# Two transformer blocks on eight cores: the first transfers regrouped, the rest held back, and a new list of steps

## The chip, the cores and the metric

The kernel runs on the 8 cores of one Trainium2 chip. Two cores share one batch element and each delivers 128 of its 256 tokens; no core talks to another. The metric is the device time in microseconds (us) of the slowest core, so a change must help the core that ends last. A difference under about 2% is counted as no difference.

## The reference

`x` is 4 x 256 x 128, the context 4 x 64 x 96. Two blocks follow each other, each with self attention, cross attention and a feed-forward part:

```
# block 0: 16 heads of 8
h = layernorm(x);  x = x + mha(h, h)             # phase sa0
h = layernorm(x);  x = x + mha(h, context)       # phase ca0
h = layernorm(x);  x = x + gelu(h @ w1.T + b1) @ w2.T + b2    # phase ff0
# block 1: 16 heads of 64
x = attn(ln(x), ln(x)) + x                       # phase sa1
x = attn(ln(x), context) + x                     # phase ca1
h = ln(x) @ Wp + bp; a, gate = split(h); x = (a * gelu(gate)) @ Wf + bf + x   # phase ff1
```

Every matrix is float32. All weights and biases are inputs, so each core must load 7 MB.

## The kernel before

Everything lives in SBUF; nothing is tiled but the tokens (two tiles of 128). The program has one long list of **steps**, the text `ORDER` (L87 to L96). A step is a token such as `q0` (query projection of `sa0`), `b0` (scores that give the row maxima), `c0` and `e0` (scores again, then the maxima taken off), `pv0` (probabilities times values), `ln`, `nm`, `T` (layernorm statistics, normalised rows `z`, their transpose to `h`). Each of TensorE (PE), ScalarE (ACT) and VectorE (DVE) walks the same list and issues only its own part of a step, in that order. GpSimd (POOL) has its own fixed order. The engines meet through semaphores, so a token's place sets what every one of the three engines has to finish before it: an engine never passes over a piece that waits. Tokens under `pre:` are work on weights or context alone: `ck0`, `ck1`, `cv1` (keys and values of the context), `qk` (the product of the query and key weights of `sa1`, two pieces), `g1` and `vw` (the like for `ca1`), and `hot`, two matmuls of 256 columns on zeros whose result nobody reads.

Results of TensorE go to 8 PSUM banks used in turn (`Ring`, 7 from the step `w2` of `ff0` on). A step waits until its bank was emptied by the last reader (`bank_taken`) and tells that it is full (`bank_full`).

What the prediction speaks of, by phase:

- **Start.** SP issues `x`, `wq0`, `wv0`, the context (`ct` twice, `kv0`), `rows`, `wb`, `kv1`, `wc`, `wd` (L305 to L315); ACT issues `vec` and `wk0` (L668, L669). PE does 9 matmuls on zeros (L344), then the two transposes of `sa0` (L352), `bd` (L363), `q0` and `k0` (L358), which need `dense`, copies that ACT makes of `wq0` and `wk0` (L679), then `v0` (L369, needs `wv0`), then the first `b0` (L381, needs `kph`, L693).
- **sa0.** `b0` fills two banks, which DVE reduces (L867); `e0` waits for the maxima of its four banks and for ACT's exponentials (L698) of an earlier round, for lack of banks.
- **ca0.** `n0` (L501) gives rows whose maxima DVE takes (L893); `x0` (L515) turns them, ACT copies them to `augc` (L725); `s0` (L509) computes scores, `a0` (L524) adds the maxima, ACT takes exponentials (L734, four per token tile); `pvc0` (L428) for the second tile needs the last of them.
- **ff0.** `T`, then `w1` (L551) and ACT's gelus (L789), then `w2` (L562). `up` is DVE's copy of the sum into `x` (L881). `qk` is L574 on PE and L796 on ACT.
- **sa1.** `t1` (L583): ACT copies it to `th` (L799), DVE makes the rest `tl` (L943). `v1`: values, copied by ACT (L803). `r1`: scores; DVE takes maxima (L920), ACT exponentials and sums (L704), DVE a reciprocal (`n1`, L924), POOL (6 of 8) or DVE (2 of 8, L929) divides; `x1` transposes on PE (L608), DVE copies out (L933); `pv1` (L620) and `wo1` (L643) follow.

Of the kernel before, what the change touches and what calls it, by code (L numbers as in the profile page):

```python
# [27 lines left out]
P = 128  # L28
# [3 lines left out]
QT = TOK // P  # L32
# [35 lines left out]
WA_AT, WA_N = offsets({"wq0": 4 * P, "wk0": 4 * P, "wv0": P})  # L68
# [16 lines left out]


ORDER = """  # L87
pre: hot sa0: ln ln nm nm T pre: hot hot sa0: T pre: hot hot sa0: bd q0 k0 v0 v0 b0 b0 c0 b0 e0 b0 b0 pre: ck0 sa0: c0
e0 b0 pv0 b0 b0 pv0 c0 e0 c0 e0 o0 o0 pv0 pv0 o0 o0 ca0: ln ln sa0: oT oT wo0 ca0: nm sa0: wo0 pre: ck1 ca0: nm T pre:
hot ca0: T up q0c up q0c n0 n0 s0 x0 pre: hot ca0: a0 x0 pre: hot hot ca0: a0 pvc0 pre: hot hot hot ca0: pvc0 o0 o0  # L90
ff0: ln ln nm ca0: oT ff0: nm ca0: oT ff0: up ca0: wo0 wo0 pre: cv1 ff0: T up T sa1: ln pre: qk ff0: w1 w1 sa1: ln
ff0: w1 sa1: nm ff0: w1 w2 pre: qk hot sa1: nm T split T split up up t1 t1 v1 r1 r1 r1 r1 n1 n1 n1 t1 n1 t1 v1 x1 v1
v1 r1 x1 r1 n1 x1 r1 n1 x1 r1 n1 pv1 x1 pv1 n1 x1 x1 wo1 x1 pv1 pv1 wo1 ca1: ln sa1: wo1 ca1: nm sa1: wo1 pre: g1 ca1:
up T s1 s1 s1 nr s1 pre: vw ca1: pT pT pvc1 nr pT pT pvc1 pvc1 pvc1 nr pre: hot hot ca1: nr ff1: ln pre: hot ff1: nm T
pre: hot ff1: up pre: hot ff1: wp wp wp wp w2
"""  # L96


# [67 lines left out]
def build(nc, x_in, ctx_in, wa_in, wb_in, wc_in, wd_in, kv0_in, kv1_in, vec_in, rows_in, out):  # L166
# [5 lines left out]
                 pvc0=1, n0=2, x0=1, s0=4, w1=1, qk=2, t1=1, v1=1, r1=1, x1=1, pv1=1, s1=1, pT=1, wp=1)  # L172
# [4 lines left out]
    with ctx:  # L177
# [56 lines left out]
        bank = [ctx.enter_context(nc.psum_tensor(f"bank{i}", [P, BANK], F32)) for i in range(RING + 1)]  # L234
        sums = bank[RING]

        x_loaded, vec_loaded, rows_loaded = sem("x_loaded"), sem("vec_loaded"), sem("rows_loaded")
        wq0_loaded, wk0_loaded, wv0_loaded = sem("wq0_loaded"), sem("wk0_loaded"), sem("wv0_loaded")
        wb_loaded, wc_loaded, wd_loaded = sem("wb_loaded"), sem("wc_loaded"), sem("wd_loaded")
        ctx_loaded, kv1_loaded = sem("ctx_loaded"), sem("kv1_loaded")  # L240
        stored = sem("stored")
# [32 lines left out]
        def tile(t):  # L274
            return slice(t * P, (t + 1) * P)
# [26 lines left out]

        @block.sync
        def _(sp):
            sp.dma_start(x[:], x_in.rearrange("(t p) d -> p t d", p=P)).then_inc(x_loaded, 16)  # L305
            sp.dma_start(w("wq0", 0, 4 * P), wa_in[:, WA_AT["wq0"]:WA_AT["wq0"] + 4 * P]).then_inc(wq0_loaded, 16)
            sp.dma_start(w("wv0", 0, D), wa_in[:, WA_AT["wv0"]:WA_AT["wv0"] + D]).then_inc(wv0_loaded, 16)
            for twice in range(2):
                sp.dma_start(ct[:, twice, :], ctx_in).then_inc(ctx_loaded, 16)
            sp.dma_start(kv0[:], kv0_in).then_inc(ctx_loaded, 16)  # L310
            sp.dma_start(rows[:].rearrange("p a d -> p (a d)"), rows_in.partition_broadcast(P)).then_inc(rows_loaded, 16)
            sp.dma_start(wb[:], wb_in).then_inc(wb_loaded, 16)
            sp.dma_start(kv1[:].rearrange("p a n -> p (a n)"), kv1_in).then_inc(kv1_loaded, 16)
# [343 lines left out]
        def _(act):  # L657
# [8 lines left out]
                act.activation(unused[:, n:n + 1], unused[:, 4:5], func)  # L666

            act.dma_start(vec[:], vec_in).then_inc(vec_loaded, 16)  # L668
            act.dma_start(w("wk0", 0, 4 * P), wa_in[:, WA_AT["wk0"]:WA_AT["wk0"] + 4 * P]).then_inc(wk0_loaded, 16)  # L669
            act.wait_ge(half_set, 2)  # L670
            load_table(ACT.Exp, 0)
            act.wait_ge(vec_loaded, 16)
            first_head = ident.rearrange("k (g s d) -> k g s d", g=4, d=HD0)[:, :, 0:1, :]
            act.activation(every[:].rearrange("k (g s d) -> k g s d", g=4, d=HD0), first_head.broadcast_to([P, 4, NT0, HD0]), ACT.Copy).then_inc(every_set, 1)
            act.activation(identr[:], ident, ACT.Copy).then_inc(ident_set, 1)
            for a, (name, loaded) in enumerate((("wq0", wq0_loaded), ("wk0", wk0_loaded))):
                act.wait_ge(loaded, 16)
# [131 lines left out]
        def _(dve):  # L809
# [6 lines left out]
            def residual(ph, t):  # L816

                if ph == "sa0":
                    dve.wait_ge(x_loaded, 16)
                    return x[:, t, :]  # L820
                before = PHASES[PHASES.index(ph) - 1]
                if before in ("sa0", "ca0"):
                    return filled(("wo0", before, t))[0][:, 0:D]
                dve.wait_ge(sums_full, sums_nth[before])
                return sums[:, tile(t)]
# [264 lines left out]
```

## Time and profile before

| | us |
|---|---|
| median of 2 runs (99.64 to 100.31) | 99.97 |
| the profiled execution | 99.21 |
| its span, slowest core (core 4) | 97.3 |
| spans of the 8 cores | 96.2 to 97.3 |
| PE busy in the span | 86.7 (89%) |
| DVE, ACT, POOL busy | 53.9, 52.0, 32.1 |
| end of the 9 matmuls on zeros (L344), earliest and latest core | 5.3, 5.7 |

The span runs from the first to the last instruction of a core; about 1.9 us of the execution's time lie outside it. In the chain of work that ended last PE has 73%, DVE 10%, ACT 6%, POOL 4%. A row of the time line gives the start, the duration, the engine, the line, the operation with its output and input, a count, and in brackets how long the engine sat idle before it and what it waited for. The duration of a row with a count reaches from the first start to the last end.

### The profile page before, as it was taken

Reading aid. Unit: us, or ns where it says so; the run is one execution under the profiler, and the core shown is the slowest. Engines: PE = TensorE matmul, PEld = TensorE weight load, DVE = VectorE, ACT = ScalarE, POOL = GpSimd, SP = SyncE. Lnnn points to the kernel's source line nnn. Section 1 sums busy time; section 2 is a strip of 40 time slices with the busy share of each in tenths; the row PEclk is TensorE's granted clock in tenths of the full one; section 3 lists DMA queues with packets and bytes.
Section 4 is the critical chain, followed back from the end, with each engine's and each line's share of the span. In section 5 each row is a group of like instructions: output and inputs, shape, how many; then the busy total and the mean of one; then the engine's idle time right before and its main releaser. Section 6 shows DMA issues by size and latency. Waiting matters only on the chain.

```text
span 97.3 us, 2069 instructions; the slowest of 8 cores (96.2 to 97.3 us)
## 1 busy us (share of the span) xinstructions
PE 86.7 (89%) x757; PEld 70.5 (72%) x757; DVE 53.9 (55%) x151; ACT 52.0 (53%) x139; POOL 32.1 (33%) x54
## 2 busy tenths in 40 slices
PE   4997999999969997989999799999999979796880
PEld 3786767487349555839799589989889968595870
DVE  1475993960238490046504888479986066933360
ACT  2526086559620817437695465995760244875230
POOL 6122999949204300004401310590800040422100
PEclk9999999999999999589999999999999999999998
DMA  1969999999300000000000000000000000000000
GB/s 47 234 187 301 348 328 318 351 346 318 136 0 0 3 3 0 7 0 0 0 0 7 0 0 0 0 0 0 7 0 0 0 0 7 0 0 0 0 0 27
DMA packets 2056, 7.24 MB, mean 74 GB/s; under 512 B 416, under 2 KB 1152, under 8 KB 1664
## 3 DMA queue, kind: packets, MB, share of 16 engines
q1 hardware_dynamic: 1760, 6.77, 21.6%
q10 hardware_dynamic: 288, 0.36, 1.7%
q8 instruction: 6, 0.10, 0.4%
q14 instruction: 2, 0.02, 0.1%
HBM read 7.06 MB, written 0.07 MB: 73 GB/s over the span
## 4 chain that ended last, share of the span: by engine, by line
PE 73%; DVE 10%; ACT 6%; POOL 4%; issue 3%; ACTq 0%
PE bank L333 9%; PE bank L393 4%; PE bank L416 4%; PE bank L620 4%; PE bank L403 4%; PE bank L583 4%; PE bank L344 4%; PE bank L608 4%; POOL rstd L955 3%; PE bank L546 3%; PE bank L562 3%; PE bank L381 3%; PE bank L653 2%; PE bank L643 2%; PE bank L631 2%
## 5 line engine op out<-in xcount | busy, mean ns | idle before, releaser
L955 POOL TENSOR_TENSOR rstd<-ve,minus_half 128x1 f32<-128x1 f32 x10 | 5.5, 550 | 35.7 <-DVE ve L845 35.5
L867 DVE TENSOR_REDUCE mx<-bank 128x2 fp32r<-128x512 f32 x16 | 9.9, 684 | 2.3 <-PE bank L381 2.1
L698 ACT ACTIVATE probs<-bank 128x512 f32<-128x512 f32 x16 | 8.3, 604 | 4.7 <-PE bank L403 4.6
L841 DVE BATCH_NORM_STATS2 stats<-bank 128x6 f32<-128x128 f32 x8 | 2.4, 294 | 11.9 <-PE bank L562 4.6
L704 ACT ACTIVATE pn<-bank,less 128x256 f32<-128x256 f32 x16 | 7.4, 477 | 2.7 <-DVE less L920 2.7
L1015 POOL TENSOR_TENSOR pn<-pn,rden 128x512 f32<-128x512 f32 x6 | 6.1, 1040 | 6.9 <-DVE rden L924 6.9
L832 DVE RECIPROCAL rden<-bank 128x8 f32<-128x8 f32 (+1 forms) x6 | 1.3, 220 | 10.9 <-PE bank L436 10.8
L546 PE MATMUL bank<-blank 128*128 128x256 f32 x36 | 7.1, 325 | 0.0
L963 POOL TENSOR_TENSOR xb<-x,rows 128x128 f32<-128x128 f32 x9 | 4.0, 458 | 7.2 <-DVE x L881 7.1
L666 ACT ACT_TABLE_LOAD x4 | 5.1, 1283 | 1.8 <-issue 1.7
L546 PEld LDWEIGHTS bank<-blank 128*128 128x128 f32 x36 | 5.7, 215 | 0.5 <-issue 0.3
L920 DVE TENSOR_REDUCE less<-bank 128x2 f32<-128x512 f32 x8 | 5.5, 687 | 0.4 <-PE bank L333 0.2
L933 DVE COPY probs<-bank 128x512 f32<-128x512 f32 x8 | 5.4, 681 | 0.4 <-PE bank L608 0.4
L344 PE MATMUL bank<-blank 128*128 128x512 f32 x9 | 3.8, 598 | 1.5 <-DVE blank L837 1.5
L352 PE MATMUL bank<-vec,z 128*128 128x128 f32 x10 | 3.1, 314 | 2.0 <-DVE z L848 1.8
L393 PE MATMUL bank<-qf,kp 32*128 32x256 f32 x64 | 4.6, 400 | 0.4 <-issue 0.4
L333 PE MATMUL bank<-hh,th 128*128 128x256 f32 x16 | 4.8, 302 | 0.0
L403 PEld LDWEIGHTS bank<-identr,mx 128*128 128x128 f32 x32 | 4.0, 188 | 1.1 <-issue 1.0
L403 PE MATMUL bank<-identr,mx 128*128 128x256 f32 x32 | 4.8, 292 | 0.0
L608 PE MATMUL bank<-vec,pn 128*128 128x128 f32 x32 | 4.7, 276 | 0.0
L888 DVE TENSOR_SCALAR h<-bank,vec 128x128 f32<-128x128 f32 x10 | 4.1, 405 | 0.9 <-PE bank L352 0.8
L333 PE MATMUL bank<-hh,tl 128*128 128x256 f32 x16 | 4.5, 283 | 0.0
(159 smaller groups left out, 218.4 us busy)
## 6 DMA issues: line engine op xcount, KB each, us to landing
wd<-wd_in SPq DMA_DIRECT2D x1, 1792.0 KB, 20.0
kv<-kv_in SPq DMA_DIRECT2D x1, 1536.0 KB, 11.5
wc<-wc_in SPq DMA_DIRECT2D x1, 1536.0 KB, 15.5
wb<-wb_in SPq DMA_DIRECT2D x1, 704.0 KB, 7.7
rows<-rows_in SPq DMA_DIRECT2D x1, 384.0 KB, 5.0
wa<-wa_in ACTq DMA_DIRECT2D x1, 256.0 KB, 5.4
wa<-wa_in SPq DMA_DIRECT2D x1, 256.0 KB, 5.2
x<-x_in SPq DMA_DIRECT2D x1, 128.0 KB, 2.9
```

The lines of the kernel that those rows point to most:

```text
L333: ins = pe.matmul(dst, a[p], b[q], start=start and n == 0, stop=stop and n == 2)
L344: pe.matmul(sums[:], blank[:, 0:P], blank[:], start=True, stop=True)
L393: pe.matmul(ps[:, k * TOK:(k + 1) * TOK], kp[r, i, tile(k)], qf[r, :], start=k == 0, stop=False, tile_position=(R * g, 0), skip_group_chec ...
L403: ins = pe.matmul(bank[b][:].rearrange("p (k q) -> p k q", k=QT)[:, :, tile(q)], mx0[:, q, i, g:g + 1].broadcast_to([P, P]), identr[:].uns ...
L546: pe.matmul(ps[:, 0:TOK], blank[:, 0:P], blank[:, 0:TOK], start=True, stop=True)
L608: ins = pe.transpose(ps[:, tile(QT * g + t)], pn[:, i % NP, g, tile(t)], ident)
L698: act.activation(probs[:, slot_of[(*step, g)], :], ps[:], ACT.Exp, scale=SCALE0).then_inc(done, 1)
L704: ins = act.activation(pn[:, i % NP, g, :], ps[:, g * TOK:(g + 1) * TOK], ACT.Exp, bias=less1[:, n:n + 1], accum_out=rsum1[:, n:n + 1])
L867: dve.tensor_reduce(mx0[:, :, n, 2 * half + g], ps[:].rearrange("p (q k) -> p q k", q=QT), AX_X, ALU.max, negate=True).then_inc(done, 1)
L920: dve.tensor_reduce(less1[:, 2 * i:2 * i + 2], ps[:].rearrange("p (g k) -> p g k", g=2), AX_X, ALU.max, negate=True).then_inc(less1_set, 1)
L955: pool.tensor_tensor(rstd[:, i:i + 1], ve[:, i:i + 1], minus_half[:], ALU.pow).then_inc(rstd_set, 1)
L1015: pool.tensor_tensor(p, p, spread(rden1[:, 2 * i:2 * i + 2], TOK), ALU.mult).then_inc(pool_normed, 1)
```

## The change

The transfers: `x` is loaded as two transfers of one tile each, with a semaphore each. The first query and key weights come as one transfer of 512 KB on ACT's queue, behind `vec`, in place of two of 256 KB on two queues. SP then waits until this transfer has landed before it issues `wv0` and everything behind it.

The list of steps is new from `T` of `sa0` on; it has the same 181 steps, 18 `hot` among them.

```diff
 ORDER = """
-pre: hot sa0: ln ln nm nm T pre: hot hot sa0: T pre: hot hot sa0: bd q0 k0 v0 v0 b0 b0 c0 b0 e0 b0 b0 pre: ck0 sa0: c0
-e0 b0 pv0 b0 b0 pv0 c0 e0 c0 e0 o0 o0 pv0 pv0 o0 o0 ca0: ln ln sa0: oT oT wo0 ca0: nm sa0: wo0 pre: ck1 ca0: nm T pre:
-hot ca0: T up q0c up q0c n0 n0 s0 x0 pre: hot ca0: a0 x0 pre: hot hot ca0: a0 pvc0 pre: hot hot hot ca0: pvc0 o0 o0
-ff0: ln ln nm ca0: oT ff0: nm ca0: oT ff0: up ca0: wo0 wo0 pre: cv1 ff0: T up T sa1: ln pre: qk ff0: w1 w1 sa1: ln
-ff0: w1 sa1: nm ff0: w1 w2 pre: qk hot sa1: nm T split T split up up t1 t1 v1 r1 r1 r1 r1 n1 n1 n1 t1 n1 t1 v1 x1 v1
-v1 r1 x1 r1 n1 x1 r1 n1 x1 r1 n1 pv1 x1 pv1 n1 x1 x1 wo1 x1 pv1 pv1 wo1 ca1: ln sa1: wo1 ca1: nm sa1: wo1 pre: g1 ca1:
-up T s1 s1 s1 nr s1 pre: vw ca1: pT pT pvc1 nr pT pT pvc1 pvc1 pvc1 nr pre: hot hot ca1: nr ff1: ln pre: hot ff1: nm T
-pre: hot ff1: up pre: hot ff1: wp wp wp wp w2
+pre: hot sa0: ln ln nm nm T pre: hot sa0: T pre: hot hot hot sa0: bd q0 k0 v0 v0 b0 b0 c0 e0 b0 pre: ck0 sa0: b0 c0 b0
+e0 pv0 b0 b0 pv0 c0 e0 c0 b0 o0 e0 o0 pv0 pv0 o0 o0 ca0: ln sa0: oT oT pre: hot sa0: wo0 ca0: ln sa0: wo0 pre: ck1
+ca0: nm nm T pre: hot ca0: up T q0c pre: hot ca0: up q0c n0 n0 x0 s0 a0 x0 pre: qk ca0: a0 pvc0 pre: hot hot ca0: pvc0
+o0 o0 oT ff0: ln ln pre: hot ca0: oT wo0 ff0: nm nm ca0: wo0 pre: g1 ff0: T T up up w1 w1 w1 sa1: ln ln nm ff0: w1 w2
+sa1: up nm pre: qk sa1: T split pre: hot sa1: T split t1 t1 t1 r1 v1 r1 n1 r1 r1 v1 n1 n1 n1 t1 v1 x1 v1 x1 r1 x1 x1
+n1 r1 r1 r1 n1 up pv1 pv1 n1 n1 x1 x1 wo1 x1 x1 ca1: ln sa1: pv1 pv1 wo1 wo1 ca1: nm sa1: wo1 pre: cv1 ca1: up T pre:
+hot ca1: s1 s1 s1 nr s1 pre: vw ca1: pT pT pvc1 pT nr pT nr pvc1 pvc1 nr ff1: ln ca1: pvc1 pre: hot hot ff1: nm T pre:
+hot hot ff1: up pre: hot ff1: wp wp wp wp w2
 """
...
         @block.sync
         def _(sp):
-            sp.dma_start(x[:], x_in.rearrange("(t p) d -> p t d", p=P)).then_inc(x_loaded, 16)
-            sp.dma_start(w("wq0", 0, 4 * P), wa_in[:, WA_AT["wq0"]:WA_AT["wq0"] + 4 * P]).then_inc(wq0_loaded, 16)
+            for t in range(QT):
+                sp.dma_start(x[:, t, :], x_in[tile(t), :]).then_inc(x_loaded[t], 16)
+            sp.wait_ge(wqk0_loaded, 16)
             sp.dma_start(w("wv0", 0, D), wa_in[:, WA_AT["wv0"]:WA_AT["wv0"] + D]).then_inc(wv0_loaded, 16)
...
             act.dma_start(vec[:], vec_in).then_inc(vec_loaded, 16)
-            act.dma_start(w("wk0", 0, 4 * P), wa_in[:, WA_AT["wk0"]:WA_AT["wk0"] + 4 * P]).then_inc(wk0_loaded, 16)
+            act.dma_start(wa[:, 0:WA_AT["wv0"]], wa_in[:, 0:WA_AT["wv0"]]).then_inc(wqk0_loaded, 16)
...
-            for a, (name, loaded) in enumerate((("wq0", wq0_loaded), ("wk0", wk0_loaded))):
-                act.wait_ge(loaded, 16)
+            act.wait_ge(wqk0_loaded, 16)
+            for a, name in enumerate(("wq0", "wk0")):
                 tripled = w(name, 0, 4 * P).rearrange("c (n g s d) -> c g n s d", n=NT0, g=4, d=HD0)
...
                 if ph == "sa0":
-                    dve.wait_ge(x_loaded, 16)
+                    dve.wait_ge(x_loaded[t], 16)
                     return x[:, t, :]
```

The first place is SP's queue at the start of the program. Ahead of the first instruction every engine waits for the others once.

```order
-L305 DMA x<-x_in 128x2x128
-L306 DMA wa<-wa_in 128x512
-L307 DMA wa<-wa_in 128x128
-L309 DMA ct<-ctx_in 96x64 x2
+L307 DMA x<-x_in 128x128 x2
+L309 DMA wa<-wa_in 128x128
+L311 DMA ct<-ctx_in 96x64 x2
```

Of the two transfers to `wa` that SP had, the first (`wq0`) is gone to ACT's queue; the second (`wv0`) now waits for it to land, and eight more transfers stand behind that wait.

The second place is ACT in `ca0`, from the first turned maxima (`augc`) to the last exponentials (`probs`), before:

```order
L725 ACTIVATE augc<-bank1 128x128 [waits bank_full1]
L734 ACTIVATE probs<-bank5 128x2x128 [waits first_scores]
L734 ACTIVATE probs<-bank6 128x2x128 [waits first_scores]
L734 ACTIVATE probs<-bank7 128x2x128 [waits first_scores]
L734 ACTIVATE probs<-bank0 128x2x128 [waits first_scores]
L725 ACTIVATE augc<-bank2 128x128 [waits bank_full2]
L734 ACTIVATE probs<-bank5 128x2x128 [waits bank_full5]
L734 ACTIVATE probs<-bank6 128x2x128 [waits bank_full6]
L734 ACTIVATE probs<-bank7 128x2x128 [waits bank_full7]
L734 ACTIVATE probs<-bank0 128x2x128 [waits bank_full0]
```

And the same place with the change:

```order
L727 ACTIVATE augc<-bank5 128x128 [waits bank_full5]
L736 ACTIVATE probs<-bank6 128x2x128 [waits first_scores]
L736 ACTIVATE probs<-bank7 128x2x128 [waits first_scores]
L736 ACTIVATE probs<-bank0 128x2x128 [waits first_scores]
L736 ACTIVATE probs<-bank1 128x2x128 [waits first_scores]
L727 ACTIVATE augc<-bank2 128x128 [waits bank_full2]
L798 ACTIVATE wqk<-bank3 128x4x128 [waits bank_full3]
L798 ACTIVATE wqk<-bank4 128x4x128 [waits bank_full4]
L736 ACTIVATE probs<-bank6 128x2x128 [waits bank_full6]
L736 ACTIVATE probs<-bank7 128x2x128 [waits bank_full7]
L736 ACTIVATE probs<-bank0 128x2x128 [waits bank_full0]
L736 ACTIVATE probs<-bank1 128x2x128 [waits bank_full1]
```

The two copies of `wqk`, which came in `ff0`, now stand between the second turned maxima and the second four exponentials.

The third place is DVE in `sa1`, from the first `tl` to the fourth copy of probabilities, before:

```order
L943 TENSOR_TENSOR tl<-bank4,th 128x512
L943 TENSOR_TENSOR tl<-bank5,th 128x512
L920 TENSOR_REDUCE less1<-bank0 128x2
L920 TENSOR_REDUCE less1<-bank1 128x2
L920 TENSOR_REDUCE less1<-bank2 128x2
L920 TENSOR_REDUCE less1<-bank3 128x2
L924 RECIPROCAL rden1<-rsum1 128x2 x3
L943 TENSOR_TENSOR tl<-bank4,th 128x512
L924 RECIPROCAL rden1<-rsum1 128x2
L943 TENSOR_TENSOR tl<-bank5,th 128x512
L933 COPY probs<-bank0 128x512
L920 TENSOR_REDUCE less1<-bank3 128x2
```

And the same place with the change:

```order
L945 TENSOR_TENSOR tl<-bank4,th 128x512
L945 TENSOR_TENSOR tl<-bank5,th 128x512
L945 TENSOR_TENSOR tl<-bank6,th 128x512
L922 TENSOR_REDUCE less1<-bank0 128x2
L922 TENSOR_REDUCE less1<-bank2 128x2
L926 RECIPROCAL rden1<-rsum1 128x2
L922 TENSOR_REDUCE less1<-bank3 128x2
L922 TENSOR_REDUCE less1<-bank4 128x2
L926 RECIPROCAL rden1<-rsum1 128x2 x3
L945 TENSOR_TENSOR tl<-bank6,th 128x512
L935 COPY probs<-bank1 128x512
L935 COPY probs<-bank3 128x512
```

The third `tl` moved ahead of the first maxima, and the first reciprocal between the maxima. On ACT, which walks the same list, the first `v1` copy now stands behind the first exponentials and the second ahead of the fourth `th`.

## Rows read from the trace of the kernel before

**Rows 1.** Spans and mean granted clock of three cores.

```profile
core 4: 97.3 us, clock 0.980
core 5: 97.1 us, clock 0.996
core 6: 96.2 us, clock 1.000
```

**Rows 2.** Time line, PE, the first `b0` of cores 4, 5, 6 in turn.

```profile
8.75 0.74 PE L381 MATMUL bank<-kph,qh 32*128 32x256 f32 x8 [0.26 <-ACT kph L693]
...
9.90 0.39 PE L381 MATMUL bank<-kph,qh 32*128 32x256 f32 x2 [0.26 <-ACT kph L693]
...
9.19 0.77 PE L381 MATMUL bank<-kph,qh 32*128 32x256 f32 x8 [0.26 <-ACT kph L693]
```

**Rows 3.** Time line, core 5, `dense` and the first `q0` and `k0`.

```profile
7.64 0.51 ACT L679 ACTIVATE dense<-wa 128x128 f32<-128x128 f32 x2 [3.64 <-DMA wa<-wa_in]
8.10 1.10 PE L358 MATMUL bank<-h,dense 128*128 128x256 f32 x4
```

**Rows 4.** Transfers of core 4: KB, and us from issue to landing.

```profile
wc<-wc_in SPq DMA_DIRECT2D x1, 1536.0 KB, 15.5
...
wa<-wa_in ACTq DMA_DIRECT2D x1, 256.0 KB, 5.4
...
x<-x_in SPq DMA_DIRECT2D x1, 128.0 KB, 2.9
...
vec<-vec_in ACTq DMA_DIRECT2D x1, 93.0 KB, 2.7
wa<-wa_in SPq DMA_DIRECT2D x1, 64.0 KB, 5.1
```

**Rows 5.** Time line, core 4, POOL's first work behind the split of `wc`.

```profile
29.99 1.16 POOL L955 TENSOR_TENSOR rstd<-ve,minus_half 128x1 f32<-128x1 f32 x2 [5.03 <-DVE ve L845]
```

**Rows 6.** Time line, core 3, in `ca0`.

```profile
35.03 1.15 PE L509 MATMUL bank<-qc,kx 32*128 32x256 f32 x16
36.22 0.33 PE L515 MATMUL bank<-identr,mxc 128*128 128x128 f32 x1
...
36.92 0.44 PE L524 MATMUL bank<-augc,maskx 32*128 32x128 f32 x8
37.39 1.21 ACT L734 ACTIVATE probs<-bank 128x256 f32<-128x256 f32 x4 [0.52 <-PE bank L524]
...
39.29 1.21 ACT L734 ACTIVATE probs<-bank 128x256 f32<-128x256 f32 x4 [0.52 <-PE bank L524]
...
40.68 0.64 PE L428 MATMUL bank<-probs,vb 128*32 128x128 f32 x16
```

**Rows 7.** Time line, core 3, in `ff0`.

```profile
46.47 1.16 PE L574 MATMUL bank<-wc 64*128 64x128 f32 x16
...
46.78 0.40 DVE L888 TENSOR_SCALAR h<-bank,vec 128x128 f32<-128x128 f32 x1
47.56 1.99 PE L551 MATMUL bank<-h,wb 128*128 128x256 f32 x8
47.66 1.08 ACT L796 ACTIVATE wqk<-bank 128x512 f32<-128x512 f32 x2 [0.42 <-PE bank L574]
```

**Rows 8.** Time line, core 4, ACT and DVE in `sa1`, then its last `pv1`.

```profile
58.86 2.85 DVE L920 TENSOR_REDUCE less<-bank 128x2 f32<-128x512 f32 x4 [0.20 <-PE bank L333]
...
59.65 0.47 ACT L704 ACTIVATE pn<-bank,less 128x256 f32<-128x256 f32 x1 [1.08 <-DVE less L920]
...
63.25 1.12 ACT L799 ACTIVATE th<-bank 128x512 fp32r<-128x512 f32 x2
...
64.68 0.67 DVE L943 TENSOR_TENSOR tl<-bank,th 128x512 fp32r<-128x512 f32 x1
...
74.16 1.97 PE L620 MATMUL bank<-probs,v 128*64 128x128 f32 x32
74.27 0.69 DVE L933 COPY probs<-bank 128x512 f32<-128x512 f32 x1 [0.26 <-PE bank L608]
```

More of the change, by code:

```diff
@@ L235, in build @@
         sums = bank[RING]
-        x_loaded, vec_loaded, rows_loaded = sem("x_loaded"), sem("vec_loaded"), sem("rows_loaded")
-        wq0_loaded, wk0_loaded, wv0_loaded = sem("wq0_loaded"), sem("wk0_loaded"), sem("wv0_loaded")
+        x_loaded = [sem(f"x_loaded{t}") for t in range(QT)]
+        vec_loaded, rows_loaded = sem("vec_loaded"), sem("rows_loaded")
+        wqk0_loaded, wv0_loaded = sem("wqk0_loaded"), sem("wv0_loaded")
         wb_loaded, wc_loaded, wd_loaded = sem("wb_loaded"), sem("wc_loaded"), sem("wd_loaded")
```

## The prediction

> **What bounds the kernel now.** I read the cores first, then the chain of waits, then the time line around each place that moves. The cores end within 1.1 us of each other [rows 1]. Setting each span beside the start of that core's first `b0` [rows 2] gives a rule: 97.1 - 9.90 = 87.2 on core 5, 96.2 - 9.19 = 87.0 on core 6, and on the five cores besides these and core 4 it is 86.9 to 87.2 too. So a core is done about 87.1 us after its first `b0`, and the cores differ only in how early that starts. Core 4 is the exception, 97.3 - 8.75 = 88.55: its granted clock is the lowest, 0.980 [rows 1], and the 1.45 us too many are what that clock cost it. I therefore ask two things: when does the first `b0` start, and what do 87.1 us become?
>
> Behind the first `b0` TensorE is the bound in most places: 86.7 us busy of 97.3, and 73% of the chain. The new list holds the same steps, so TensorE's own work is unchanged and only its waits can move. Three kinds count: ACT's exponentials in `ca0`, the layernorm in `ff0`, and DVE in the second half of `sa1`.
>
> **The start.** On core 5 `dense` begins at 7.64 because the weights land only then, and `q0` starts at 8.10, behind the first half of `dense` [rows 3]. From `q0` to the first `b0` it is 9.90 - 8.10 = 1.80. The change puts only 733 KB (`x`, `vec`, `wq0`, `wk0`) on the engines first. Before, two 256 KB transfers took up to 5.4 from issue, with everything else beside them, and `x` and `vec`, first in their queues, 2.9 and 2.7 [rows 4]. Between those rows I take 3.9 for the merged 512 KB: issued at 1.2, landed at 5.1, and `dense` ready by 5.6. Then TensorE's own queue is the bound. Between the first transpose and `bd` stand 8 `hot` matmuls in either list, but only 2 rather than 4 before the second transpose, so that one comes about 0.4 earlier and its `h` is no bound either. That leaves `q0` at about 7.6 on core 5: first `b0` at 9.4 instead of 9.90, **-0.5**. On cores 4 and 6, whose weights were in time, nothing is gained. `x` by tiles is priced at nothing: the 9 matmuls on zeros end at 5.3 to 5.7 whatever `x` does, and they cover it. If that cover were gone, it would be worth at most the 0.6 between DVE's two rounds of statistics.
>
> The new wait: behind `wqk0` SP holds `wv0`, and `v0` stands in front of `b0` on TensorE. `v0` may start at 7.6 + 1.1 = 8.7 at no cost, as `kph` is not there before 9.3 and the two `v0` take 0.6. `wv0` is issued at about 5.2 and I give it the 2.7 to 2.9 of `vec` and `x`, the rows that also start a queue with nothing ahead: landed by 8.1, hidden. The bounds are far apart: if it takes the 5.1 it takes now [rows 4], it lands at 10.3, and `b0` waits until 11.1, +1.7 against 9.4. The Trainium skill ("DMA: Bandwidth & Descriptors", section "Anatomy of one DMA — SWDGE (gpsimd) path") puts a fixed cost of about 2.0 us on each transfer, plus its bytes at 436 GB/s. By that `wv0` would need an estimated 2.15 us and be hidden; by the row of 5.1 the sum would be 1.7 higher; the 2.7 of `vec` with 93 KB lies near the page's figure. The later loads have slack: `wc`, 15.5 from issue [rows 4], lands at 21.4 on core 4 and moves by 1 to 4 us; POOL splits it in 1.04 + 2.40 and then sat idle for 5.03 until `ca0` needed it at 29.99 [rows 5]. On core 3, where that idle time was 3.8, the far end would cost 0.2.
>
> **sa0.** `e0` is pulled ahead of `b0`, so the first exponentials start 0.4 earlier and a stall of 0.15 goes; the last `b0` is pushed behind `c0`, and the last `e0` then waits for its maxima, two reductions of 0.6. I walk it to **+0.1**, between -0.5 (only the gain) and +0.5 (only the loss).
>
> **ca0.** Before, `s0` fills the wait for the maxima: it ran from 35.03, and `x0` came at 36.22 [rows 6]. Now `x0` stands in front of `s0`, so TensorE idles until 36.22 and then needs 1.1 for `s0`: `a0` starts at 37.4 instead of 36.92, and so do the exponentials, +0.5. Then `qk` sits between the second `x0` and the second `a0`. TensorE has room for its 1.1 there, where two `hot` stood. ACT has none: `wqk` takes it 1.08 [rows 7], in front of the second four exponentials, which began at 39.29 [rows 6]. The walk: exponentials from 37.87, `augc` from 38.95, `wqk` at 39.25 when `qk` is finished, exponentials from 40.3. That is **+1.0**, and `pvc0`, which began at 40.68 right behind them, follows. Bounds +0.5 (only the first shift) and +1.5 (both in full).
>
> **ff0.** `qk` leaves the place between `T` and `w1`: it held TensorE from 46.47 to 47.56. The second `h` was ready at 46.78 + 0.40 = 47.2, and with both `h` ahead of both `up` (0.28 of DVE each, one of which stood in between) it is ready at 46.95; `w1` starts at 47.0 instead of 47.56 [rows 7]: **-0.55**. Bounds -1.1 (all of `qk`) and 0. `g1` in place of `cv1` in the layernorm gap, and `cv1` in place of `g1` later, are 1.95 against 1.90 of TensorE, both inside the waits for DVE and POOL, and cost nothing; without that cover they would cost 0.05.
>
> **sa1.** TensorE is busy here nearly all the time, but DVE is too, from its fourth `tl` (64.68) to its last copy (74.27 + 0.69 = 74.96), and the last `pv1`, half of the 1.97 from 74.16, starts at that copy [rows 8]. So what delays DVE's fourth `tl` delays the phase. With the third `t1` (0.95 of TensorE) in front, the third `tl` (0.6) keeps DVE until 59.4, where the first maxima began at 58.86 [rows 8]; the exponentials follow 0.8 behind, at 60.2 rather than 59.65, and take 0.9 a step. Then ACT does the first `v1` copy (0.55) between them and the second one ahead of the fourth `th`, against one `th` less: 60.2 + 4 x 0.9 + 2 x 0.55 = 64.9, the fourth `th` ends at 65.4, where both had ended at 64.4 [rows 8]. DVE, which stands at the fourth `tl` with two finished transposes queued behind it, goes on at 65.45 instead of 64.68, carries one `up` more (0.24), but waits less for TensorE: its last copy ends at about 75.9. TensorE loses 0.85 there, and `up` between the two `nm` gives 0.15 of delay at the phase's start. I take **+0.9**, between 0 (TensorE alone counts) and +1.7 (each waits in full).
>
> **ca1 and ff1.** The same work in the same order on DVE and ACT; `hot` fills time before `h` is there. 0.
>
> **The sum.** 87.1 + 0.1 + 1.0 - 0.55 + 0.9 = 88.55. Core 5: 9.4 + 88.55 = 97.95, against 97.1. Core 4, if it starts as early and pays the clock again: 98.75, against 97.3. I take the middle of these, 98.35, against a span of 97.3: +1.05, so 99.21 + 1.05 = 100.25 for the profiled execution. The median of the runs shown is 0.76 above that execution; granting half of this difference gives **100.6**.
>
> **Rivals.**
> 1. *The queue losses don't appear.* ACT's `wqk` copies slip into a wait that I misjudge, and DVE catches up in `sa1`. For it: the new list fills gaps of TensorE, and DVE and ACT are each busy only just over half the span. Against it: neither engine passes over a waiting piece, and both places end with that engine. Then 100.6 - 1.9 = 98.7, between 98.0 and 99.5.
> 2. *The held transfer stalls the start.* `wqk0` lands late and `wv0` takes as long as now; the first `v0` waits at the front of TensorE's queue with `b0` behind it. It decides from a landing of `wv0` after 8.7; at 10.3 it costs 1.7, which is 102.3, slower by more than 2%. For it: 5.1 for 64 KB. Against it: that one had over 600 KB ahead of it or beside it.
> 3. *The regrouping does nothing.* The merged transfer lands as late as the two did, `dense` stays at 7.64 on core 5, and only the new list counts: 100.6 + 0.5 = 101.1.
>
> **How the numbers follow.** The forecast has 0.58, with an own range of 99.4 to 101.9; rival 1 has 0.25, rival 2 0.09, rival 3 0.08. About 2% is what counts as a difference here: 97.97 and 101.97. Below lies a quarter of rival 1, 0.06; above lie rival 2 and the upper tails of the forecast and rival 3, 0.14; 0.80 stay between. The range 98.4 to 102.2 leaves about 0.09 out below (the lower part of rival 1) and 0.11 above.
>
> **What would show it.** In the new profile: `dense` before 6 on every core, and the first `b0` at 9.2 to 9.5 with no wait of `v0` for a transfer (start); TensorE idle about 1.1 before the first `x0`, and `wqk` copies in front of the second exponentials with `pvc0` right behind those (ca0); `w1` less than 0.3 after `h` (ff0); DVE waiting about 2 us for `th` in the middle of `sa1`, then busy to its last copy, and TensorE idle over 1 us before its last `pv1` (sa1). The distance from the first `b0` to the end of the span should be near 88.5; at 87.1 or below the walk through the list is wrong, and if `b0` starts after 10 the start is.

## The result and the profile after

| | before | after |
|---|---|---|
| median of the runs | 99.91 us (10 runs) | 101.61 us (11 runs) |
| ratio, 95% interval | | 1.0158 (1.0099 to 1.0217) |
| the profiled execution, its span | 99.21, 97.3 | 102.02, 100.2 |
| first `b0`, earliest and latest core | 8.75, 9.90 | 9.71, 12.45 |
| first `b0` to the end of the span, core 3 | 87.1 | 87.7 |

The changed kernel is 1.6% slower, less than the 2% taken as a difference here, but the interval excludes no change. The interval also reaches past 2%, so a loss of that size is not ruled out. Every ratio here leaves out the executions that lie more than 1.5% above the fastest of their kernel or in which one half of the chip ran slower (the profiled one of after, 102.02, is one of these), and the medians do not. The forecast was 100.6 with 98.4 to 102.2: the time lies in the range, 1.0 above the figure.

I took the cores first, as before. Spans and mean granted clock:

```profile
core 1: 100.2 us, clock 0.983
...
core 3: 97.4 us, clock 0.999
core 4: 97.9 us, clock 1.000
core 5: 99.8 us, clock 0.983
core 6: 98.4 us, clock 0.998
core 7: 100.1 us, clock 0.983
```

Where before they lay within 1.1 us [rows 1], they now lie 2.8 apart. The time line of PE gives the first `b0` of cores 3, 6 and 1 (before: [rows 2]):

```profile
9.71 0.77 PE L383 MATMUL bank<-kph,qh 32*128 32x256 f32 x8 [0.34 <-ACT kph L695]
...
10.70 0.74 PE L383 MATMUL bank<-kph,qh 32*128 32x256 f32 x8 [0.33 <-ACT kph L695]
...
12.32 0.66 PE L383 MATMUL bank<-kph,qh 32*128 32x256 f32 x8
```

97.4 - 9.71 = 87.7, 98.4 - 10.70 = 87.7, 100.2 - 12.32 = 87.9. The rule of a fixed distance holds again with 87.7 in place of 87.1; core 5 alone has 89.2. So the list costs 0.6 and the rest is the start. The stages between marks that both kernels have, on core 3 and within 0.1 of that on the cores at full clock (in parentheses the phase in which the difference lies):

| stretch | before | after | change |
|---|---|---|---|
| first `b0` to `oT` (sa0) | 19.16 | 18.81 | -0.35 |
| `oT` to `n0` | 5.19 | 5.20 | 0 |
| `n0` to the second `pvc0` (ca0) | 6.82 | 7.58 | +0.76 |
| to the first `w1` (ff0) | 6.88 | 6.35 | -0.53 |
| to the first `t1` | 7.02 | 7.03 | 0 |
| to the statistics of `ca1` (sa1) | 22.50 | 23.24 | +0.74 |
| to the end (ca1, ff1) | 19.52 | 19.48 | -0.04 |

The start, on core 1, the slowest. DVE, then PE, then the windows (busy us of each engine with the number of instructions, granted clock, share of the DMA engines' time, GB/s):

```profile
2.88 0.29 DVE L843 BATCH_NORM_STATS2 stats<-x 128x6 f32<-128x128 f32 x1 [1.48 <-DMA x<-x_in]
...
6.38 0.29 DVE L843 BATCH_NORM_STATS2 stats<-x 128x6 f32<-128x128 f32 x1 [2.80 <-DMA x<-x_in]
...
7.02 0.35 DVE L850 TENSOR_SCALAR z<-x,mv,rstd 128x128 f32<-128x128 f32 x1
```

```profile
7.42 0.33 PE L354 MATMUL bank<-vec,z 128*128 128x128 f32 x1 [1.52 <-DVE z L850]
...
9.49 2.05 PE L360 MATMUL bank<-h,dense 128*128 128x256 f32 x4
```

```profile
6.00:8.00 2.00, 0.57 (x3) 0.36 (x3) 1.10 (x5) 0.51 (x2) 0.62 (x1) 1.00 0.13 37
8.00:10.00 2.00, 1.79 (x10) 1.75 (x11) 1.18 (x5) 0.00 (x0) 0.00 (x0) 0.74 0.43 49
10.00:12.00 2.00, 2.00 (x8) 1.68 (x6) 0.70 (x3) 0.90 (x2) 0.00 (x0) 0.50 0.50 142
```

The first tile of `x` is there at 2.88, earlier than anything before (on core 5 before, DVE began at 3.68), but the second only at 6.38; before, the second statistics began at 4.2 to 5.1 on all cores. The list has `ln ln nm nm`, so DVE makes no `z`, not even that of the first tile, until the second tile has landed. With `ln nm ln nm` the first `z` would not have to wait for it; that order was not run. TensorE is through its zeros, two `hot` included, at 5.9 and idles 1.52. Behind that its granted clock falls from 1.00 to 0.50 (1.2 instead of 2.4 GHz), and `q0` and `k0`, 1.10 before [rows 3], take 2.05. On all cores: where TensorE idled 0.3 to 1.0 ahead of the first transpose (3 to 6) `q0` and `k0` took 1.11; where it idled 1.5 to 1.8 (0, 1, 2, 7) they took 1.8 to 2.05, and `b0` began after 12.

Transfers of core 1 (KB, us from issue to landing), to be read against [rows 4]:

```profile
wc<-wc_in SPq DMA_DIRECT2D x1, 1536.0 KB, 17.4
...
wa<-wa_in ACTq DMA_DIRECT2D x1, 512.0 KB, 5.4
...
x<-x_in SPq DMA_DIRECT2D x2, 64.0 KB, 3.7
...
wa<-wa_in SPq DMA_DIRECT2D x1, 64.0 KB, 1.7
```

The 512 KB take 5.4 from 1.2, so `dense` begins at 6.2 to 7.0. The held `wv0`, issued at 6.6, takes 1.7. The 3.7 of `x` is the median of its two tiles: 2.1 for the first, 5.2 for the second. The second tile and the 512 KB are issued at the same moment, about 1.17, on two queues.

The places that the prediction walked in `ca0` and `sa1`, on core 3:

```profile
37.69 1.21 ACT L736 ACTIVATE probs<-bank 128x256 f32<-128x256 f32 x4 [0.95 <-PE bank L526]
...
39.05 1.09 ACT L798 ACTIVATE wqk<-bank 128x512 f32<-128x512 f32 x2
40.02 1.22 ACT L736 ACTIVATE probs<-bank 128x256 f32<-128x256 f32 x4
...
41.30 0.64 PE L430 MATMUL bank<-probs,vb 128*32 128x128 f32 x16
...
64.31 0.66 ACT L801 ACTIVATE th<-bank 128x512 fp32r<-128x512 f32 x1
...
65.06 0.69 DVE L945 TENSOR_TENSOR tl<-bank,th 128x512 fp32r<-128x512 f32 x1 [0.88 <-ACT th L801]
...
73.16 2.48 DVE L935 COPY probs<-bank 128x512 f32<-128x512 f32 x4
```

As walked, the `wqk` copies stand in front of the second exponentials, with `pvc0` right behind those, 0.62 later than before [rows 6] and 0.76 later counted from `n0`. DVE's fourth `tl` waits for `th`, with four copies still to do at 73.16. [Rows 8] are of core 4, whose `sa1` began at another time, so here is the same `tl` on core 3 before:

```profile
64.07 0.67 DVE L943 TENSOR_TENSOR tl<-bank,th 128x512 fp32r<-128x512 f32 x1
```

Counted from the first `t1` (54.58 before, 54.68 after) it begins 10.38 instead of 9.49 behind, 0.89 later. Of the signs that the prediction named for `sa1`, DVE waits 0.88 for `th` there rather than about 2 (two waits of 0.75 for ACT's exponentials stand ahead of it), and TensorE does not idle over 1 us ahead of its last `pv1`.

### The profile page after: what moved, and what is told of

Its sections match the earlier page's. It is cut to its first block, busy times and chain, and to the rows that moved or that the text cites. A ratio compares the mean times of both kernels' runs of the same rounds, so it can differ in the third digit from the quotient of the medians.

```text
span 100.2 us, 2069 instructions; the slowest of 8 cores (97.4 to 100.2 us)
## 1 busy us (share of the span) xinstructions
PE 86.2 (86%) x757; PEld 71.5 (71%) x757; DVE 54.2 (54%) x151; ACT 51.8 (52%) x139; POOL 32.2 (32%) x54
## 3 DMA queue, kind: packets, MB, share of 16 engines
q1 hardware_dynamic: 1632, 6.51, 21.1%
## 4 chain that ended last, share of the span: by engine, by line
PE 51%; DVE 20%; ACT 11%; DMA 5%; POOL 5%; issue 4%; SPq 0%; DVEq 0%; ACTq 0%
DMA x<-x_in 5%; PE bank L395 4%; PE bank L405 4%; PE bank L418 4%; ACT pn L706 4%; POOL rstd L957 3%; PE bank L564 3%; DVE less L922 3%; PE bank L585 3%; PE bank L548 3%; DVE probs L935 2%; ACT probs L736 2%; PE bank L383 2%; PE bank L645 2%; PE bank L622 2%
## 5 line engine op out<-in xcount | busy, mean ns | idle before, releaser
L957 POOL TENSOR_TENSOR rstd<-ve,minus_half 128x1 f32<-128x1 f32 x10 | 5.6, 556 | 32.7 <-DVE ve L847 32.5
L843 DVE BATCH_NORM_STATS2 stats<-bank 128x6 f32<-128x128 f32 x8 | 2.4, 294 | 10.7 <-PE bank L564 3.9
L405 PE MATMUL bank<-identr,mx 128*128 128x256 f32 x32 | 5.5, 301 | 0.1
L354 PEld LDWEIGHTS bank<-vec,z 128*128 128x128 f32 x10 | 1.4, 145 | 5.7 <-DVE z L850 5.7
L610 PEld LDWEIGHTS bank<-vec,pn 128*128 128x128 f32 x32 | 3.6, 140 | 1.4 <-POOL pn L1017 0.9
```

The lines of the kernel that those rows point to most:

```text
L405: ins = pe.matmul(bank[b][:].rearrange("p (k q) -> p k q", k=QT)[:, :, tile(q)], mx0[:, q, i, g:g + 1].broadcast_to([P, P]), identr[:].uns ...
L610: ins = pe.transpose(ps[:, tile(QT * g + t)], pn[:, i % NP, g, tile(t)], ident)
L957: pool.tensor_tensor(rstd[:, i:i + 1], ve[:, i:i + 1], minus_half[:], ALU.pow).then_inc(rstd_set, 1)
```

## The experiments

My theory now: the list costs 0.6, what `ca0` and `sa1` lose above what `sa0` and `ff0` gain; the transfers cost the rest, because the second tile of `x` lands late, and the idle time behind it costs TensorE its clock. Rivals: the held transfers are what costs (in `wv0`, or later); or the merged 512 KB are simply too late for `dense`.

### The list alone (e1_list_only)

```diff
+ the new ORDER; the transfers as before
```

> The new list with the transfers of before. Theory: the list costs 0.6 us of every core and no more (from the first b0 to the end 87.7 instead of 87.1, stage by stage sa0 -0.35, ca0 +0.76, ff0 -0.51, sa1 +0.73), and the rest of the loss is the start; so the first b0 is at 8.7 to 9.9 as before, and the ratio is 1.002 to 1.009. Rival A (the list alone is the loss): ratio 1.016 and first b0 late too. What I predicted for the list alone was +1.45 us, a ratio near 1.014.

Measured: 100.56 against 99.77, ratio 1.0061 (1.0013 to 1.0109). The distance from `b0` to the end is 87.6 to 87.7 and every stage is that of after within 0.05 us; the first `b0` begins at 9.0 to 10.2. The list's cost is its own and doesn't depend on the start.

### The transfers alone (e2_transfers_only)

```diff
+ the new transfers and the hold; the old ORDER
```

> The new transfers with the list of before. Theory: the second tile of x shares the engines with the 512 KB transfer and lands 2 to 3 us behind the first, so the second row statistics start at 5 to 6.4 on most cores, the first b0 at 9.7 to 12.4, and the distance from it to the end is 87.1; ratio 1.008 to 1.02. Rival A (the list is the loss): ratio 1.00. My prediction's start term would give 0.995.

Measured: 100.94 against 99.77, ratio 1.0084 (1.0025 to 1.0144). The second statistics begin at 5.0 to 6.5 on every core; the first `b0` at 9.7 to 10.2 on seven and at 12.16 on core 1, where PE idles 1.67 and `q0` alone takes longer than both projections did:

```profile
7.55 0.33 PE L354 MATMUL bank<-vec,z 128*128 128x128 f32 x1 [1.67 <-DVE z L850]
...
9.32 1.20 PE L360 MATMUL bank<-h,dense 128*128 128x256 f32 x2
```

From `b0` to the end it is 87.0 to 87.3. 0.61% and 0.84% together are 1.45%, against 1.58% measured: within the intervals the two halves add.

### `x` in one transfer (e3_x_whole)

```diff
-            for t in range(QT):
-                sp.dma_start(x[:, t, :], x_in[tile(t), :]).then_inc(x_loaded[t], 16)
+            sp.dma_start(x[:], x_in.rearrange("(t p) d -> p t d", p=P)).then_inc(x_loaded[0], 16)
```

> The changed kernel with x in one transfer of 128 KB at the head of SP's queue, as before; the merged weights and the hold stay. Theory (the second tile is late because it is issued beside the 512 KB transfer): both statistics start by 4.6, as before, the second transpose is no longer late, the first b0 is at 9 to 10, ratio 1.003 to 1.009. Rival B (the 512 KB transfer starves x on the engines, however x is cut): the first statistics themselves start at 4.5 to 6, and the ratio stays near 1.016. Rival C (the hold of wv0 is the loss): no change, first b0 still 10 to 12.

Measured: 101.01, ratio 1.014 (1.0068 to 1.0212), a miss, and not to be told from the changed kernel. The start did what I expected: one transfer of 128 KB with the 512 KB beside it gives DVE its second statistics at 4.2 to 4.6, no core's clock falls there, and the first `b0` begins at 8.9 to 9.9 on six cores. On cores 3 and 4 it is 10.1 and 10.2: there `v0` waits for the held `wv0`, the place that the prediction's second rival named. Core 4:

```profile
9.55 0.68 PE L370 MATMUL bank<-wa,h 128*128 128x128 f32 x4 [1.07 <-DMA wa<-wa_in]
10.17 0.51 PE L382 MATMUL bank<-kph,qh 32*128 32x256 f32 x8
```

The time, however, didn't follow the start, so something else had to be slower. Behind the start two things were to be seen: the stretch from `oT` to `n0` was 0.17 longer on cores 1 and 6, and on cores 2 and 4 `ca0` ran at half clock for part of the time and took 9.13 instead of 7.58. Core 4, the slowest with 99.4, has both the wait of `v0` and the slow `ca0`. The 512 KB took 4.5 to 5.4 here and `b0` began early on six cores, so the rival that they are simply too late for `dense` falls. And this run shows what delays the second tile (that `x` is cut in two, with the 512 KB beside the second part), but not what that delay costs in time.

### Without the hold (e4_no_gate)

```diff
-            sp.wait_ge(wqk0_loaded, 16)
```

> The changed kernel without SP's wait: all transfers are issued at once behind x, the rest stays. Theory: the hold keeps nobody waiting (v0 waited for its weights on one core of eight only, 0.2 us), and it is the second tile of x that is late, so that stays late (5 to 6.5) or gets later with more beside it; ratio 1.010 to 1.03. Rival C (the hold is the loss): first b0 at 9 to 9.9 and ratio 1.007 or less.

Measured: 102.04, ratio 1.0247 (1.0153 to 1.0341). Without the hold everything at the start is late together. Transfers of core 5:

```profile
wa<-wa_in ACTq DMA_DIRECT2D x1, 512.0 KB, 7.0
...
x<-x_in SPq DMA_DIRECT2D x2, 64.0 KB, 4.0
...
wa<-wa_in SPq DMA_DIRECT2D x1, 64.0 KB, 6.7
```

The second statistics begin at 5.3 to 6.7, the first `b0` at 10.2 to 12.5. So the hold does not cause the late tile. That it saves time is not shown: the interval overlaps that of the changed kernel, and the latest `b0` (12.5) is the same.

### More zeros at the start (e5_more_zeros, one execution)

```diff
-WARM = 9
+WARM = 16
```

> The changed kernel with 16 instead of 9 matmuls on zeros at the start, which keep TensorE busy to about 7.2 while it would wait for the late second tile. Theory (the late tile costs twice: by the wait itself, and on the cores where TensorE then idles 1 to 1.7 us, by the half clock of what follows, q0 starting 1.3 instead of 0.4 behind the last h and taking 1.9 to 2.1 with k0 instead of 1.1): all cores have q0 and k0 in 1.1, first b0 at 9.6 to 10.8, none at 12. Rival (the cores at 12 are late for their transfers alone): first b0 still spreads to 12.

Measured: 102.6 in the one execution. `q0` and `k0` take 1.11 on all eight cores, so none lost its clock there, but the 16 matmuls on zeros last until 7.1 to 8.2, later than the late `z` (6.17 on core 0), and put the first transpose behind themselves. Core 0:

```profile
1.45 6.75 PE L346 MATMUL bank<-blank 128*128 128x512 f32 x16 [1.45 <-DVE blank L839]
...
8.28 0.27 PE L354 MATMUL bank<-vec,z 128*128 128x128 f32 x1
...
9.59 1.11 PE L360 MATMUL bank<-h,dense 128*128 128x256 f32 x4
```

The first `b0` begins at 10.4 to 11.5, and the slowest core (100.7) is one whose `ca0` ran at half clock. In this execution filling the idle time held the clock; the late tile is not mended by it.

### The weights behind `x` on one queue (e6_wqk_behind_x)

```diff
             for t in range(QT):
                 sp.dma_start(x[:, t, :], x_in[tile(t), :]).then_inc(x_loaded[t], 16)
+            sp.dma_start(wa[:, 0:WA_AT["wv0"]], wa_in[:, 0:WA_AT["wv0"]]).then_inc(wqk0_loaded, 16)
             sp.wait_ge(wqk0_loaded, 16)
...
-            act.dma_start(wa[:, 0:WA_AT["wv0"]], wa_in[:, 0:WA_AT["wv0"]]).then_inc(wqk0_loaded, 16)
```

> The changed kernel with the 512 KB transfer issued by SP behind both tiles of x, on the same queue, instead of by ACT beside them. Theory (two queues share the engines, and on one queue what is issued first is served first): the second tile lands by 3.9, the second statistics start at 4.0 to 4.4, dense at 6 to 7, first b0 at 9 to 10 where wv0 is in time; ratio 1.002 to 1.010. Rival B (the engines are simply short of bandwidth for 733 KB): second statistics at 5 to 6.4 still, ratio 1.015.

Measured: 102.36, ratio 1.0191 (1.0099 to 1.0283), a miss. Again the start was what I wanted: second statistics at 3.5 to 4.6, the 512 KB in 4.8 to 5.3 although issued 0.5 later, first `b0` at 9.1 to 9.7 on all eight cores, the earliest last core of all these kernels, although `v0` now waits 0.15 to 0.46 for the held `wv0` on five cores. Yet core 3 has a span of 99.5 and core 7 100.6. Core 3, PE, POOL and DVE between the end of `sa0` and `ca0`:

```profile
29.05 1.04 POOL L1007 CAST wvh<-wc 128x1024 fp32r<-128x1024 f32 x1 [7.96 <-DMA wc<-wc_in]
...
30.17 2.34 POOL L1009 TENSOR_TENSOR wvl<-wc,wvh 128x1024 fp32r<-128x1024 f32 x1
...
30.96 0.15 DVE L847 TENSOR_SCALAR ve<-mv 128x1 f32<-128x1 f32 x1
...
32.47 1.07 POOL L957 TENSOR_TENSOR rstd<-ve,minus_half 128x1 f32<-128x1 f32 x2
...
33.52 0.33 PE L355 MATMUL bank<-vec,z 128*128 128x128 f32 x1 [1.58 <-DVE z L850]
```

```profile
34.00:36.00 2.00, 2.00 (x9) 1.77 (x9) 1.02 (x4) 0.73 (x3) 0.91 (x2) 0.64 0.00 0
36.00:38.00 2.00, 1.57 (x4) 0.52 (x2) 1.19 (x2) 0.53 (x2) 0.00 (x0) 0.51 0.01 4
```

This is the answer for cores 3, 4 and 7 of e6. The hold postpones not `wv0` alone but all that stands behind it, and the last but one of these is `wc`. POOL waits for `wc` from 21, splits it from 29.05 to 32.5 and only then takes up `ca0`'s `rstd`, which DVE had asked for at 31.1 (the row has no idle time in front: it stands directly behind the split). TensorE idles 1.58, and in the 4 us behind that its clock is 0.64 and 0.51. From `oT` to `n0` core 3 needs 7.02 instead of 5.20, cores 4 and 7 5.9 and 6.0. The split began at 21.1 to 23.5 before, at 24.8 to 28.5 after, and at 24.5 to 29.1 here. In the changed kernel most cores started so late themselves that `rstd` was not wanted earlier; once the start is mended, the late `wc` shows. It does not explain everything: core 5 of e6 (98.4) has 5.19 from `oT` to `n0` and 9.13 in `ca0`, so it paid the clock without that wait, core 7 paid both (10.24 in `ca0`), and in e3 the late `wc` cost only the 0.17 of cores 1 and 6.

### `ca0` as before (e7_old_ca0)

Against the new list:

```diff
-x0 s0 a0 x0 pre: qk ca0: a0 pvc0 pre: hot hot ca0: pvc0 o0 o0 oT
+s0 x0 pre: hot ca0: a0 x0 pre: hot hot ca0: a0 pvc0 pre: hot hot hot ca0: pvc0 o0 o0 oT
...
-sa1: up nm pre: qk sa1: T split pre: hot sa1: T split
+sa1: up nm pre: qk qk sa1: T split pre: hot sa1: T split
```

The transfers are those of before.

> The new list with the part of ca0 from n0 to the second pvc0 as before, and both qk together in the layernorm gap ahead of sa1; transfers of before. Theory (ACT's wqk copies and x0 ahead of s0 cost the 0.76 of ca0, while qk out of ff0 gives 0.52): n0 to pvc0 6.83 again instead of 7.58, the other stages as in the list-only kernel; from the first b0 to the end 86.9 to 87.1, ratio 0.997 to 1.000. Rival (two qk don't fit the gap): up to 0.5 is lost between w1 and t1, 87.5.

Measured: 99.93 against 100.0, ratio 1.0007 (0.9947 to 1.0068). `n0` to `pvc0` is 6.82 again; `w1` keeps its gain (6.36) and the stage with the second `qk` is unchanged (7.02). All of `ca0`'s 0.76 comes from this one piece, and `qk` costs nothing where it stands now.

### `ca0` and `sa1` as before (e9_mended_list)

Against the list of e7:

```diff
-sa1: up nm pre: qk qk sa1: T split pre: hot sa1: T split t1 t1 t1 r1 v1 r1 n1 r1 r1 v1 n1 n1 n1 t1 v1 x1 ...
+sa1: nm pre: qk qk sa1: T split T split up up t1 t1 v1 r1 r1 r1 r1 n1 n1 n1 t1 n1 t1 v1 x1 ...
```

The list is cut here; the rest of `sa1` is that of before too.

> As the last, and in addition sa1 as in the list of before; transfers of before. Theory (in sa1 the third tl ahead of the maxima and the second v1 copy ahead of the fourth th make DVE late, 0.73): t1 to the statistics of ca1 22.5 instead of 23.24; from the first b0 to the end 86.1 to 86.3 against 87.1 before, ratio 0.990 to 0.993: faster than both kernels. Rival (the gain of sa0 and ff0 is given back by the qk pair): ratio 1.00.

Measured: 99.30 against 100.0, ratio 0.9941 (0.9888 to 0.9994). That is faster than the kernel before by less than the 2% that count as a difference. The distance from `b0` to the end is 86.1 to 86.2, 0.9 below before: `sa0` gives 0.35 and `ff0` 0.5, and `sa1` is back at 22.51. The new list held gains of 0.9 and two losses of 0.75 each.

### The split of `wc` moved on GpSimd (e10_split_later, e12_after_split_later)

```diff
+                if ph == "ca0":
                     pool.wait_ge(wc_loaded, 16)
                     weights = w("wv1", 0, H * HD1)
                     pool.tensor_copy(wvh[:], weights).then_inc(wv_split, 1)
```

The block stood in `sa0`; it now follows `ca0`'s `rstd` and biases. Nothing needs the halves before `sa1`. First with the transfers of e6:

> As e6, but GpSimd splits the value weights (wvh, wvl, 3.4 us, waiting for wc) only behind ca0's reciprocal roots and biases instead of ahead of them. Theory A (the hold moves the whole row of later transfers, so wc lands at 25 to 29 us instead of 21 to 23.5, and GpSimd, which waits for it, is late with ca0's rstd; TensorE idles, and its clock falls behind the idle time): oT to n0 is 5.2 on every core (e6: 5.2, but 5.9 to 7.0 on cores 3, 4 and 7), no rstd of ca0 stands directly behind wvl, first b0 9.0 to 9.8, b0 to end 87.7 except where n0 to pvc0 runs at half clock; ratio to the kernel before 1.000 to 1.009. Theory B (the loss of e6 is the clock in ca0 alone, whatever wc does): still cores with 98.4 to 100.6, ratio 1.013 to 1.025.

Measured: 99.71 against 99.68, ratio 1.0027 (0.9977 to 1.0078), where e6 had 1.0191. `oT` to `n0` is 5.19 or 5.20 on all eight cores, `b0` to the end 87.6 to 87.8, the first `b0` at 9.1 to 9.9, spans 96.8 to 97.6. The row of core 3 in place of the one above, with the split behind it:

```profile
30.71 1.16 POOL L957 TENSOR_TENSOR rstd<-ve,minus_half 128x1 f32<-128x1 f32 x2 [9.94 <-DVE ve L847]
...
34.94 2.35 POOL L1010 TENSOR_TENSOR wvl<-wc,wvh 128x1024 fp32r<-128x1024 f32 x1
```

The stretch from `oT` to `n0` is mended on every core. That none of them paid the clock in `ca0` belongs to this profile; whether the moved split does that too stays open. Then in the changed kernel, transfers as they are:

> The changed kernel with that one step of GpSimd moved, its transfers as they are. In the profile of after only one core of 8 had its rstd directly behind wvl, so theory A gives little here: the first b0 stays 9.7 to 12.5 (second x tile late), ratio 1.010 to 1.016. If wc was the main loss of after as well: ratio 1.004 to 1.009.

Measured: 100.85 against 99.68, ratio 1.0135 (1.0055 to 1.0214). The second statistics begin at 4.6 to 6.6 and the first `b0` at 9.3 to 12.9, as in after. So the late `wc` is at most a small part of the changed kernel's loss. e12 and e10 have the same list and the same GpSimd and differ only in where the 512 KB are issued, beside the second tile or behind it: 1.0135 against 1.0027, medians 100.85 against 99.71, first `b0` up to 12.9 against 9.9. So the late tile costs about 1% in time, although the two intervals still overlap a little, and the list the other 0.6%. In e12, too, the held `wv0` came late once: `v0` waits 1.06 for it on core 2.

### All mended (e11_mended_all)

```diff
+ the transfers of e6, the split of e10, the ORDER of e9
```

> e10 with the list of e9 (new sa0 and ff0, old ca0 and sa1). If the parts add: e9 had 0.994 with the old start (first b0 8.9 to 11.1), the new start with nothing beside x gives first b0 9.0 to 9.8; b0 to end 86.2 on every core; spans 95.2 to 96.3, ratio 0.985 to 0.994. If the hold costs something besides x and wc (B): ratio 0.998 or more.

Measured: ratio 0.9929 (0.9872 to 0.9986), but the medians over all executions are equal, 99.71 against 99.68, so a gain over the kernel before is not shown. The mean clock is under 0.99 on 22 of the 96 cores of its 12 executions, and on 22 of 184 for the kernel before; why is open. From `b0` to the end it is 86.2 to 86.3 on six cores; first `b0` at 9.3 to 9.9 on seven. The eighth is core 6, at 11.21, the slowest with 98.1, and there the held transfer stalls the start as the prediction's second rival had it: `wv0` takes 3.2, `v0` waits for it, and behind the wait the clock falls to 0.50 from 12 on:

```profile
10.60 0.68 PE L372 MATMUL bank<-wa,h 128*128 128x128 f32 x4 [1.73 <-DMA wa<-wa_in]
```

e11 can't be told from e9: even with its repairs the regrouping of the transfers is worth nothing measurable over the old one.

## Why the prediction was right and where it was wrong

The time came out in the stated range, but only in part for the reasons given: the losses in `ca0` and `sa1` and the gain in `ff0` came as walked. **The start failed**, with the wrong sign: 0 to -0.5 was forecast, and the transfers alone cost 0.8%. The list, forecast at +1.45, cost 0.6. That the figure was only 1.0 off is in part luck: the two errors have opposite signs, and what the list cost less than forecast covered part of what the start cost more.

- **The start**, forecast -0.5 on core 5 (first `b0` at 9.4). Measured 10.57 there, 9.7 to 10.7 on four cores and over 12 on four. The step that failed is "`x` by tiles is priced at nothing: the 9 matmuls on zeros end at 5.3 to 5.7 whatever `x` does". It assumed that `x` could only come earlier, and bounded the edit at 0.6, the gain side alone. The second tile came 0.6 to 1.9 us later, the cover ended before it, and the gap cost the clock too. I had the row for it: the two 256 KB transfers took 5 us with others beside them [rows 4]. The Trainium skill ("DMA: Bandwidth & Descriptors", section "Queues, rings and completion order") says that each DMA engine takes turns between the queues, a packet from each. That fits: a tile issued together with 512 KB on the other queue is late, one issued ahead of them on the same queue is not (e6). No run here shows single packets.
- **The landing of the 512 KB**, forecast 3.9 from issue, measured 5.4 (5.0 to 5.8), within the 4.5 to 6.6 of the two of 256 KB on the eight cores with everything beside them. The 5.4 that the forecast took as its upper row was core 4's; on core 5, whose start it priced, the two had taken 6.4 and 6.6. `dense` begins at 6.2 to 7.0, against 6.0 to 7.6 before, and before 6 on no core. By the fit of the Trainium skill (the same page, section "Anatomy of one DMA — SWDGE (gpsimd) path"), 2.0 us and the bytes at 436 GB/s, an estimated 3.2 would have come out; the trace, 5.4, disagrees. The page gives that fit for transfers issued by GpSimd, and these are issued by SP and ACT. For `wv0` it gave an estimated 2.15, and the trace has 1.7 to 1.9 on seven cores of after and 2.8 on the eighth, so it is near.
- **The held transfer.** `wv0` hidden: right on seven cores, 0.20 of wait on core 4. The second rival, a `v0` that waits, with its price of 1.7, did not happen in the profile of after, but it is real: 1.04 and 1.07 on two cores of e3, 1.06 on one of e12 and 1.73 on one of e11. The third, that the regrouping does nothing, gave 101.1, nearer to 101.61 than the forecast, but not by its mechanism: `dense` on core 5 came at 6.19 rather than 7.64. For `wc` I granted a move of 1 to 4 us against slacks of 3.8 and 5.0 [rows 5]; it moved by 1.4 to 7.0, and the slack was used up on core 6 of after and on four cores of e6. The mechanism was on paper, its size was not.
- **sa0**, forecast +0.1, measured -0.35: the gain of the early `e0` came, the loss behind the late `b0` did not. Why not was not taken apart.
- **ca0**, forecast +1.0, measured +0.76. Mechanism as walked, and TensorE idled 1.13 ahead of the first `x0`, as forecast. `n0` came 0.13 earlier than in the rows of before; counted from it `a0` began 0.13 earlier than forecast (at 37.14, while `s0` runs until 37.51) and the second exponentials 0.15 earlier.
- **ff0**, forecast -0.55, measured -0.53, with `w1` directly behind `h`.
- **sa1**, forecast +0.9, measured +0.74. The forecast was walked on core 4, whose first `t1` began at 55.19. Counted from there `th` ended 10.29 behind (forecast 10.21) and DVE's last copy 20.96 (forecast 20.71, before 19.77). So DVE is even later than forecast, by 1.2 against before, while TensorE's last `wo1` comes only 0.74 later; that a delay of DVE passes on to the phase in full did not hold.
- **ca1, ff1**: 0 forecast, -0.04 measured.
- **The clock.** I carried core 4's 1.45 us over into the sum. That cost came again, on another core: core 5 of after has 9.14 instead of 7.58 in `ca0`, +1.56. In the profile of e10 no core has it. Of the 64 cores in the eight profiles with the new `ca0` 7 took over 9.1 there, of the 40 in the five with the old one 3 took over 7.6. Whether the new `ca0`, in which PE idles 1.13 ahead of the first `x0`, makes it more frequent stays open.

## What to carry to other kernels

Before you split a load so that its first part lands early, ask whether the consumer can use that part alone (here DVE's order kept it waiting for both) and whether the second part meets a large transfer on another queue; put what is wanted first ahead of the large one on the same queue. A wait in a queue delays everything behind it, and what is issued late is sometimes slow as well: look up the last transfer in it and who, on a third engine, stands in line behind that one's consumer. And mend one thing at a time with the stage table beside you: e3 and e6 mended the late tile and exposed the next waits (`wv0`, `wc`), and by the time alone both would have looked like failures.

## What the runs showed of the hardware

- A 64 KB tile issued at the same moment as 512 KB on the other queue was there up to 3.5 us after its sister issued 0.4 earlier (core 1 of after: 2.88 and 6.38). With the large one behind both on the same queue DVE's two statistics began 0.6 to 1.8 apart.
- With the hold, the 64 KB of `wv0` took 1.7 to 2.0 on most cores, but 2.5 to 4.1 on single cores of after, e3, e11 and e12, where `v0` then waited up to 1.73. Without the hold they took 4.4 to 7.3 before and in e4, up to 7.7 in e9.
- Idle times of TensorE of the same length cost the clock or not. In e4 core 3 idled 1.64 ahead of the first transpose and kept it, core 5 idled 1.65 and lost it; in e12 core 5 kept it after 1.49. The windows do not show every loss: on core 7 of e12, after 1.29 of idling, `q0` and `k0` took 2.05, as at half clock, while the granted clock of those windows is given as 1.00. In after a loss at the start cost 1.2 to 1.5: from the first transpose to the first `b0` it is 4.9 to 5.2 on cores 0, 1, 2 and 7 and 3.7 on the others.
